# Attention heads' sums through DRAM instead of through TensorE transposes, in a three-stage transformer kernel

**Profile.** How to read it: one execution, slowest core, us unless ns; L and a number is a source line. 1 busy time by engine, 2 the same in 40 slices (tenths; PEclk the granted TensorE clock), 3 DMA queues, 4 the chain that set the end, 5 groups by cost and what they waited for, 6 DMA issues and landing times.

```text
span 2621.6 us, 63604 instructions
## 1 busy us (share of the span) xinstructions
PE 2378.0 (91%) x24940; PEld 929.1 (35%) x24940; DVE 1972.1 (75%) x3260; ACT 2023.4 (77%) x3724; POOL 804.6 (31%) x1083
## 2 busy tenths in 40 slices
PE   4999987888999998999999999999998999999944
PEld 1232314322532543453333333332232532532534
DVE  7887984687688678668788889789998688688310
ACT  1788866777988877777777778788987988988921
POOL 1462432434253251223432312213141031231261
PEclk7899988998999999999999999999999999999967
DMA  6233155435324643533434342301212412412424
GB/s 156 77 101 112 58 144 155 123 96 130 94 63 111 183 125 117 155 96 122 119 110 130 94 127 82 101 19 27 63 27 73 105 35 74 121 36 62 111 76 122
DMA packets 259842, 257.55 MB, mean 98 GB/s; under 512 B 48876, under 2 KB 216620, under 8 KB 255416
## 3 DMA queue, kind: packets, MB, share of 16 engines
q1 hardware_dynamic: 248280, 245.10, 32.5%
q0 software_dynamic: 11264, 8.40, 1.8%
HBM read 189.54 MB, written 76.15 MB: 101 GB/s over the span
## 4 chain that ended last, share of the span: by engine, by line
PE 67%; DVE 16%; issue 5%; DMA 4%; ACT 4%; SPq 3%; POOL 1%; another core or an unknown queue 0%; POOLq 0%; DVEq 0%
PE psum L976 22%; PE psum L903 12%; DVE maxes L1287 11%; PE psum L938 11%; PE psum L959 5%; PE psum L1102 5%; PE psum L1113 4%; ACT probs L1168 3%; PE psum L919 2%; PE psum L1029 2%; DVE biased L1292 2%; DMA neg_max<-max_parts 2%; DMA m_y<-sorted_tokens 1%; SPq L500 1%; PE psum L1052 1%
## 5 line engine op out<-in xcount | busy, mean ns | idle before, releaser
L1168 ACT ACTIVATE probs<-psum 128x512 f32<-128x512 f32 x3072 | 1658.8, 598 | 367.9 <-PE psum L938 199.9
L1287 DVE TENSOR_REDUCE maxes<-psum 128x2 f32<-128x1024 f32 x1216 | 1437.7, 1217 | 361.3 <-PE psum L903 334.8
L976 PE MATMUL psum<-probs,v_ones 128*9 128x256 f32 (+1 forms) x11520 | 951.8, 403 | 0.0
L938 PE MATMUL psum<-q_staged,k_staged 51*128 51x512 bf16 (+1 forms) x3072 | 644.6, 385 | 64.2 <-ACT probs L1168 27.1
L903 PE MATMUL psum<-k_staged,q_staged 48*128 48x512 bf16 x3072 | 614.1, 396 | 74.9 <-DVE maxes L1287 50.0
L1292 DVE CUSTOM_DVE_ANT_0 biased<-psum,strips 128x512 bf16<-128x512 f32 x640 | 412.9, 686 | 119.8 <-PE psum L903 102.4
L689 POOL CAST max_parts<-max_turned 128x32 bf16<-128x32 f32 x96 | 20.1, 209 | 1281.3 <-DVE max_turned L1330 1281.3
L903 PEld LDWEIGHTS psum<-k_staged,q_staged 48*128 48x128 bf16 x3072 | 147.9, 93 | 718.7 <-DVE maxes L1287 363.4
L938 PEld LDWEIGHTS psum<-q_staged,k_staged 51*128 51x128 bf16 (+1 forms) x3072 | 258.6, 95 | 223.0 <-ACT probs L1168 78.2
L976 PEld LDWEIGHTS psum<-probs,v_ones 128*9 128x9 f32 x11520 | 171.2, 88 | 395.3 <-issue 279.2
L959 PE MATMUL psum<-near,ident_b 64*64 64x256 bf16 (+4 forms) x3840 | 148.7, 251 | 0.0
(11 more groups left out here) (156 smaller groups left out, 1558.5 us busy)
## 6 DMA issues: line engine op xcount, KB each, us to landing
m_w<-in_w SPq DMA_DIRECT2D x240, 256.0 KB
near<-bias_near SPq DMA_DIRECT2D x16, 1920.0 KB, 9.7
q_staged<-q_parts SPq DMA_DIRECT2D x96, 192.0 KB
k_staged<-k_parts SPq DMA_DIRECT2D x96, 192.0 KB
strips<-bias_strips SPq DMA_DIRECT2D x16, 1152.0 KB, 5.3
q_parts<-p_part SPq DMA_DIRECT2D x23, 384.0 KB
k_parts<-p_part SPq DMA_DIRECT2D x23, 384.0 KB
bias_cuts<-bias_window SPq DMA_DIRECT2D x64, 120.0 KB
```

What stands on the lines that cost most here:

```text
L938: mm_ = pe.matmul(bank[:, :], k.kst[p][rows_, j // 2, kt * P:(kt + 1) * P], k.qst[p][rows_, j // 2, half * HALF:(half + 1) * HALF], start= ...
L976: last = pe.matmul(heads_bank[32 * j:32 * j + VC, columns], k.v[:, batch_of(u) * KT + kt, u % QUADS * 4 + j, :], probs[:, step % 3 * 4 + j ...
L1168: act.activation(probs[:, step % 3 * 4 + e % 4, :], bank[:, :], ACT.Exp).then_inc(taken, 1)
L1287: dve.reduce_max(maxes[u % 2][:, half, 2 * i:2 * i + 2, t, chunk], slot, AX.X).then_inc(drained, 1)
```

**Timings so far.**

| | before |
|---|---|
| time, median of 3 (range) | 2617.65 us (2616.23 to 2624.62) |
| profiled execution, its time / span of its core | 2623.44 us / 2621.6 us |
| TensorE matmul busy | 2378.0 us, 91% |
| VectorE busy | 1972.1 us, 75% |
| ScalarE busy | 2023.4 us, 77% |
| GpSimd busy | 804.6 us, 31% |
| busy in 1400 to 1700 us (middle stage): PE / DVE / ACT | 294.53 / 254.88 / 234.45 of 300 us |
| busy in 1800 to 2200 us (stage 2): PE / DVE / ACT | 379.22 / 339.30 / 351.88 of 400 us |
| granted TensorE clock over the span | 0.955 |
| chain that ended last | PE 67%, DVE 16%, issue 5%, DMA 4%, ACT 4% |

**Computes.**

```python
def ffn(x):                                   # stages 0 and 2
    x = x + msa(layernorm(x, ln1_w, ln1_b), w_qkv, w_proj)
    return x + moe(layernorm(x, ln2_w, ln2_b), gate_w, gate_b, w1, w2)   # best of 8 experts
def msa(x, w_qkv, w_proj):                    # stage 1: + compute_bias(...) and + b_proj
    q, k, v = heads_of(x @ w_qkv)             # each (B, 16, 1024, 8)
    attn = softmax(einsum('bhnd,bhmd->bhnm', q, k) / sqrt(8))
    y = einsum('bhnm,bhmd->bhnd', attn, v)
    return y.transpose(0, 2, 1, 3).reshape(b, n, 128) @ w_proj
x = x + 0.5 * ffn(layernorm(x))
x = x + attention(layernorm(x))
x = x + 0.5 * ffn(layernorm(x))
```

**Patch.** The copy in `heads_t` is no longer transposed. Four transfers per 8 steps store its rows to DRAM as [9, head, query]. Per batch and half two transfers load them: the values as 128 rows (channel of the head, head) of 512 queries, and the sums, each head's row repeated for its 8 channels. VectorE takes the reciprocal of the whole 128 x 512 tile, GpSimd multiplies 128 x 512, and the product goes straight into the projection, whose weight rows are put in the order (channel, head) on the host. The transposes of heads and of normalised heads, with their banks and their copies on ScalarE, are gone. The reciprocal moves from 7 steps before the turn back to 3 steps before it (last batch: 2 before to 0).

```diff
+        k.heads = [[dram(f"heads{p}_{h}", [VC, H, HALF]) for h in range(2)] for p in range(2)]
...
-    heads = k.sb("heads_tokens", [P, 2, KT, H, VC])
-    heads_recip, heads_norm = k.sb("heads_recip", [P, 4, H]), k.sb("heads_norm", [P, 4, C])
+    values, sums = k.sb("values", [P, HALF]), k.sb("weight_sums", [P, HALF])
...
+    def store_heads(sp, hh):
+        u, half = divmod(hh, 2)
+        block, quad = u // QUADS, u % QUADS
+        sp.wait_ge(heads_sb, hh + 1)
+        if block >= 2 and quad == 0:
+            sp.wait_ge(heads_in, ((block - 2) * 2 + half + 1) * 32)
+        for j in range(4):
+            sp.dma_start(k.heads[block % 2][half][:, quad * 4 + j, :], heads_t[32 * j:32 * j + VC, :]).then_inc(heads_out, 16)
+
+    def load_heads(sp, n, b, h):
+        at, block = output_index[n, b, h], n * B + b
+        sp.wait_ge(heads_out, ((block * QUADS + QUADS - 1) * 2 + h + 1) * 64)
+        if at:
+            sp.wait_ge(heads_normed, at)
+        src = k.heads[block % 2][h]
+        sp.dma_start(values[:, :], src[0:D].rearrange("d h n -> (d h) n")).then_inc(heads_in, 16)
+        sp.dma_start(sums[:, :], bass.AP(src.tensor, D * H * HALF, [[0, D], [HALF, H], [1, HALF]])).then_inc(heads_in, 16)
...
+        if step % KT == 2 and KT < step <= STEPS + 2:
+            store_heads(sp, step // KT - 1)
+        for n, b, h in OUTPUTS:
+            if step == output_step(n, b, h) - (1 if (n, b, h) in LAST else 8):
+                load_heads(sp, n, b, h)
...
     def pool_heads(pool, n, b, h):
-        at, group = output_index[n, b, h], slice(h * 4, h * 4 + 4)
-        sums = heads[:, b % 2, group, :, :]
+        at = output_index[n, b, h]
         pool.wait_ge(heads_recips, at + 1)
         if at:
-            pool.wait_ge(taken, seat[("o_turn", *OUTPUTS[at - 1])] + 1)
-        pool.tensor_tensor(heads_norm[:, :, :].rearrange("p t (h d) -> p t h d", d=D), sums[:, :, :, 0:D],
-                           heads_recip[:, :, :].unsqueeze(3).to_broadcast([P, 4, H, D]),
-                           op=ALU.mult).then_inc(heads_normed, 1)
+            pool.wait_ge(taken, seat[("o_project", *OUTPUTS[at - 1])] + 1)
+        pool.tensor_tensor(ht[:, :], values[:, :], sums[:, :], op=ALU.mult).then_inc(heads_normed, 1)
...
-            if since == (-1 if (n, b, h) in LAST else -6):
+            if since == (0 if (n, b, h) in LAST else -2):
                 pool_heads(pool, n, b, h)
...
-    def pe_heads(pe, hh):
-        bank = open_bank(pe, "heads", *divmod(hh, 2))
-        pe.wait_ge(heads_sb, hh + 1)
-        for t in range(4):
-            last = pe.transpose(bank[:, t * P:(t + 1) * P], heads_t[:, t * P:(t + 1) * P], k.ident[:, :])
-        last.then_inc(scored, 1)
...
-    def pe_output_turn(pe, n, b, h):
-        bank = open_bank(pe, "o_turn", n, b, h)
+    def pe_output_project(pe, n, b, h):
+        bank = open_bank(pe, "o_project", n, b, h)
         pe.wait_ge(heads_normed, output_index[n, b, h] + 1)
-        for t in range(4):
-            last = pe.transpose(bank[:, t * P:(t + 1) * P], heads_norm[:, t, :], k.ident[:, :])
-        last.then_inc(scored, 1)
-
-    def pe_output_project(pe, n, b, h):
-        bank = open_bank(pe, "o_project", n, b, h)
-        pe.wait_ge(taken, seat["o_turn", n, b, h] + 1)
         for t in range(4):
             last = pe.matmul(bank[:, t * P:(t + 1) * P], ht[:, t * P:(t + 1) * P], w_proj[n == 1][:, :],
                              start=True, stop=True)
...
         act.wait_ge(pv, hh * KT + KT)
         if hh:
-            act.wait_ge(scored, seat[("heads", *divmod(hh - 1, 2))] + 1)
+            act.wait_ge(heads_out, hh * 64)
         act.activation(heads_t[:, :], heads_bank[:, :], ACT.Copy).then_inc(heads_sb, 1)
-
-    def act_turned_heads(act, hh):
...
-        act.activation(heads[:, block % 2, half * 4:half * 4 + 4, quad * 4:quad * 4 + 4, :],
-                       bank[:, :].rearrange("p (t j d) -> p t j d", t=4, d=32)[:, :, :, 0:VC],
-                       ACT.Copy).then_inc(taken, 1)
...
-        if since == 0:
-            bank = take(act, "o_turn", n, b, h)
-            act.activation(ht[:, :], bank[:, :], ACT.Copy).then_inc(taken, 1)
...
-        dve.wait_ge(taken, seat["heads", (n * B + b) * QUADS + QUADS - 1, h] + 1)
-        if at:
-            dve.wait_ge(heads_normed, at)
-        dve.reciprocal(heads_recip[:, :, :], heads[:, b % 2, h * 4:h * 4 + 4, :, D]).then_inc(heads_recips, 1)
+        dve.wait_ge(heads_in, (at + 1) * 32)
+        dve.reciprocal(sums[:, :], sums[:, :]).then_inc(heads_recips, 1)
...
-            if step == output_step(n, b, h) - (2 if (n, b, h) in LAST else 7):
+            if step == output_step(n, b, h) - (0 if (n, b, h) in LAST else 3):
                 dve_heads(dve, n, b, h)
...
+    heads_last = lambda m: np.ascontiguousarray(m.reshape(H, D, C).transpose(1, 0, 2).reshape(C, C))
...
-        "mid_qkv": qkv(a["attn_w_qkv"].T), "mid_proj": np.ascontiguousarray(a["attn_w_proj"].T),
+        "mid_qkv": qkv(a["attn_w_qkv"].T), "mid_proj": heads_last(a["attn_w_proj"].T),
```

More of the change, by code:

```diff
@@ L225, in taken_places @@
                 put("exp", u, e)
-        if step % KT == 2 and KT < step <= STEPS + 2:
-            put("heads", *divmod(step // KT - 1, 2))
         for n, b, h in OUTPUTS:
             since = step - output_step(n, b, h)
-            if since in (0, 1):
-                put(("o_turn", "o_project")[since], n, b, h)
+            if since == 1:
+                put("o_project", n, b, h)
             if since in (8, 9) and n != 1:
@@ L263, in stages @@
     heads_sb, heads_recips, heads_normed = k.sem("heads_sb"), k.sem("heads_recips"), k.sem("heads_normed")
+    heads_out, heads_in = k.sem("heads_out"), k.sem("heads_in")
     weights_in, chain = k.sem("weights_in"), k.sem("pool_chain")
@@ L1037, in pe_project_v @@
         last.then_inc(scored, 1)
-    def pe_output_turn(pe, n, b, h):
-        bank = open_bank(pe, "o_turn", n, b, h)
-        pe.wait_ge(heads_normed, output_index[n, b, h] + 1)
-        for t in range(4):
-            last = pe.transpose(bank[:, t * P:(t + 1) * P], heads_norm[:, t, :], k.ident[:, :])
-        last.then_inc(scored, 1)
     def pe_output_project(pe, n, b, h):
         bank = open_bank(pe, "o_project", n, b, h)
-        pe.wait_ge(taken, seat["o_turn", n, b, h] + 1)
+        pe.wait_ge(heads_normed, output_index[n, b, h] + 1)
         for t in range(4):
@@ L1125, in pe_between @@
             since = step - output_step(n, b, h)
-            if since == 0:
-                pe_output_turn(pe, n, b, h)
             if since == 1:
@@ L1208, in act_project_v, with act_output @@
                        ACT.Copy).then_inc(taken, 1)
-    def act_output(act, n, b, h, since):
+    def act_output(act, n, b, h):
         at = output_index[n, b, h]
-        if since == 0:
-            bank = take(act, "o_turn", n, b, h)
-            act.activation(ht[:, :], bank[:, :], ACT.Copy).then_inc(taken, 1)
-        else:
-            bank = take(act, "o_project", n, b, h)
-            if at:
-                act.wait_ge(o_kept, at)
-            act.activation(attended[:, :, :], bank[:, :].rearrange("p (t c) -> p t c", t=4), ACT.Copy).then_inc(taken, 1)
+        bank = take(act, "o_project", n, b, h)
+        if at:
+            act.wait_ge(o_kept, at)
+        act.activation(attended[:, :, :], bank[:, :].rearrange("p (t c) -> p t c", t=4), ACT.Copy).then_inc(taken, 1)
     def act_gate(act, n, b, h, since):
@@ L1237, in act_between @@
             since = step - output_step(n, b, h)
-            if since in (0, 1):
-                act_output(act, n, b, h, since)
+            if since == 1:
+                act_output(act, n, b, h)
             if since in (8, 9) and n != 1:
@@ L1657, in _ @@
                         act_middle(act, step)
-                if step % KT == 2 and KT < step <= STEPS + 2:
-                    act_turned_heads(act, step // KT - 1)
                 act_between(act, step)
@@ L1683, in _ @@
                             pe_middle(pe, step)
-                if step % KT == 2 and KT < step <= STEPS + 2:
-                    pe_heads(pe, step // KT - 1)
                 pe_between(pe, step)
@@ L1748 @@
         "x": a["attn_x"],
-        "mid_qkv": qkv(a["attn_w_qkv"].T), "mid_proj": np.ascontiguousarray(a["attn_w_proj"].T),
+        "mid_qkv": qkv(a["attn_w_qkv"].T), "mid_proj": heads_last(a["attn_w_proj"].T),
         "mid_b_proj": a["attn_b_proj"], "table": a["attn_rel_bias_table"],
-        "ffn_qkv": qkv(a["ffn_w_qkv"]), "ffn_proj": a["ffn_w_proj"],
+        "ffn_qkv": qkv(a["ffn_w_qkv"]), "ffn_proj": heads_last(a["ffn_w_proj"]),
         "ln1": np.stack([a["ffn_ln1_w"], a["ffn_ln1_b"]], 1), "ln2": np.stack([a["ffn_ln2_w"], a["ffn_ln2_b"]], 1),
```

**Forecast.** TensorE was taken to set the pace, with VectorE close behind outside the middle stage. Gain 98 us, less 54 for reciprocals, 5 at the end and 3 for carried maxima: 36 us less, 2582 us, range 2545 to 2618.

**Outcome.** Run time stayed within half a per cent, up by 0.47%.

The kernel takes 2632.4 us after the change (median of 10 runs, 2628.11 to 2641.0) against 2621.43 us before on the same chips. The ratio is 1.0047 with a 95% interval of 1.0034 to 1.0060: slower by 12 us. I had forecast 2582 us. The profiled execution has a span of 2638.3 us, 16.7 us more than before; at 2640.08 us it took 8 us more than the median, so sums over its intervals come out too long by about as much.

A forecast was written before the change was run, and what follows sets the result against it.

The forecast's parts named there:

- The gain of the transposes: All stages: removing 96 + 24 transpose turns frees some 130 us of TensorE at most, of which about 98 us count.
- the middle stage's part: Middle stage: TensorE is nearly always busy, so its third of the removed turns, about 43 us, counts almost whole.
- One sign that VectorE held TensorE up: Outside the middle stage: TensorE waited 0.60 us for VectorE, so only 55 us of the other 87 were taken.
- VectorE as the second limit: Outside the middle stage: VectorE is close behind TensorE, needing 1.22 us per pair of maxima.
- 54 us on the reciprocals: Stalls from 512-column reciprocals of near 4 us: 1.5 us in 8 middle groups, 3 us in 14 outer ones.
- a stall that two filled slots partly hide: At each long reciprocal: two slots TensorE fills ahead hide part, leaving 1.5 us in middle groups, 3 us in outer.
- The transfers: Stores and loads of heads' sums: 5 us at the end and 3 us for carried maxima.
- carried maxima: Outside the end: queue and traffic cost little; 3 us allowed for carried maxima landing later behind the loads.
- The end: Last half waits for store, load and long reciprocal: 7 us more, less 2 us of turns, 5 us.
- The way to the other side: VectorE paces the outer stages, 35 us of their gain counts, each reciprocal's 3.5 us is paid: 2632 us; slower had 0.13.

**Why the prediction was wrong.**

**What made the kernel slower.** Two runs between the kernel before and the kernel after split the change into three parts. With the transposes and their copies removed, no transfers, and a reciprocal over 64 of the 512 columns, the kernel gained 48 us (ratio 0.9817, 0.9801 to 0.9834). Storing and loading the sums took back 15 us (0.9876 with them). Dividing 512 columns instead of 64 on VectorE took back 45 us: the kernel after with 448 columns left undivided ran in 2584.07 us, and the full change in 2632.4 us. These parts add up to the measured +12 us (ratio 1.0047) because each is the difference of two neighbours; what checks the largest of them from outside is the kernel before with a reciprocal of 448 columns added, which took 49 us more. The main cause is therefore the reciprocal: the sums are laid out once per channel, so VectorE inverts every sum eight times over, 3344 ns instead of 544 ns for each of 24 outputs.

**The gain of the transposes was put at 98 us; it measured 48 us.** This is the step that failed. I took 0.66 us of matmuls and 0.42 us of "issue" for each group of four transposes, 130 us in all, of which 98 us were to reach the end. The 0.42 us came from the row of the weight loads, which overlap TensorE's matmuls. The matmul row of the same transposes, line L919, has 62.9 us busy and 0.0 us idle before it. Matmul rows alone give 62.9 + 15.6 = 78.5 us. The traces confirm the smaller size. Cut at the 96 copies of heads' sums, one per 8 steps, they show what an interval that lost one group and nothing else gains: it falls from 30.9 to 30.3 us or from 21.4 to 20.8 us, 0.6 us for a group. My share was too high as well: the 75% that I let through would make 59 us of the 78.5. I had let the middle stage's part, 43 us, through almost whole and a good half of the others'. The profiled executions show 18 us in each of the three stages (818.2 us to 800.2 us in the middle one). One sign that VectorE held TensorE up, 0.60 us of idle time, was also that of a weight load: the matmul row at that moment (1974.42 us) starts 0.10 us behind the end of the one before it.

With 48 for 98 us, 45 for 54 us and 15 for 8 us, the sum goes from 36 us less to 12 us more. This step alone is 50 us of that; the other two misses, 9 us too dear and 7 us too cheap, nearly cancel.

**VectorE as the second limit was seen, and its price came out about right.** I put 54 us on the reciprocals; 45 us were measured in the kernel after and 49 us in the kernel before. The duration was near too: about 4 us guessed from 64 columns, 3.34 us in the trace, 3344 - 544 = 2800 ns for 448 columns, 6.25 ns each. How the price is spread was not right, and that the total fits is in part luck. I had 3 us for each in both outer stages and 1.5 us in the middle one. The profiled executions, with and without the long reciprocal, differ by 9.2 us up to the start of stage 1, 15.2 us in stage 1 and 26.3 us in stage 2, so by about 1.2, 1.9 and 3.8 us for each of 8, 8 and 7 reciprocals. The maxima's reductions take 1215 ns for 1024 columns, 1.2 ns each. The Trainium skill, page "VectorE: DVE Perf Modes", section "First, the fixed hardware budget", says that a reciprocal is an iterative divide with a repeat count of 8, where an addition needs one slice. It gives no time. The trace has a column of the reciprocal at about five times one of a maximum; the repeats themselves no run here shows.

**How it costs was only half seen.** I thought of a stall that two filled slots partly hide. With the same work in four pieces of 128 columns, one per step, the kernel took 2618.15 us, 12 us better than the change and still 33 us above the kernel with 64 columns. So 12 of the 45 us come from the work being in one piece. The other 33 stay when it is cut; some 5 us of them are the end of the kernel, where the reciprocals were not cut, and at most another 5 us lie in stage 0, where the earlier pieces waited for their load. In stage 2 one interval with VectorE busy for 19.13 of 21.40 us took 2.80 us more work and became 2.80 us longer. The next had no more work and became 1.80 us longer, at a mean granted clock of 0.90. So even in pieces the cost is not only VectorE's time.

**The clock is part of the price.** Behind a reciprocal of 3.34 us TensorE waited 3.73 us; the granted clock fell to half (1.2 GHz) while it stood and stayed there for 6.8 us, and a pair of matmuls took 0.61 instead of 0.39 us. That interval has a mean granted clock of 0.87 against 1.00 with the short reciprocal, and grew by 5.30 us for 3.10 us of work. The Trainium skill, page "TensorE: Matmul & The Clock Gate", section "What's actually happening", says that an idle TensorE is gated to half its clock and that activity releases it. The trace agrees: at work again from 2147.09 us, TensorE has its full clock back at 2152.5 us. From the start of stage 1 to the last copy of heads the records show 72 us at the lower level, against 27 us before, 34 us with the short reciprocal and 51 us with the four pieces; with the long reciprocal added to the kernel before they show 68 us. As an estimate from these, the 21 us between one piece and four cost at most half, some 10 us, since half clock is half speed at worst. How many of the 12 us are clock and how many are waiting was not separated. Nor does the lower level come from long reciprocals alone: the run with a short one and late loads, told below, also shows 68 us of it.

**The transfers were put at 8 us (5 at the end, 3 for carried maxima); they measured 15 us.** The end was sized well with the reciprocal in it: from the last copy of heads to the end of the span it took 116.2 us before and 123.3 us after, 7 us more, of which 5.6 us are the long reciprocal and 1.5 us the rest. Nearly all of the 15 us lies ahead of stage 1, where the traces with and without transfers differ by 15.9 us. I had allowed that carried maxima (row maxima that reach the scores through DRAM) land behind the loads' traffic, and had counted some 3 us for a landing. In fact one queue issues both, in order, and a load waits in it until the heads' stores have landed: 3.0 us ahead of the first load, after the stores of a projection's parts had been issued in between, and 8.0 us ahead of the second. At the first the maxima were ready at 246.88 us and issued at 250.54 us, and TensorE waited 5.33 us ahead of its matmuls, against 2.18 us without transfers. The two intervals around the first two loads take 26.1 us each with transfers and 20.7 and 20.4 us without: 11 of the 15 us.

With the loads two steps later those two took 23.8 and 20.9 us, but the whole kernel became slower by 30 us: VectorE stood 32 us more waiting for the late loads, with the maxima behind it. In the ten intervals of stages 1 and 2 where it stood, 25.1 us together, 30.4 us were lost. With the reciprocal and the multiplication moved as well, the waits were gone and so was the loss in seven of the ten, but the kernel still stayed 17 us above the one with the loads in place, mostly because the multiplication then queued behind other work on GpSimd and TensorE waited for it, in the three others. So the order of the queue explains the loss at the first loads; that it explains all of the 15 us is not shown.

**The way to the other side.** I had written down 2632 us as the time if VectorE paced the outer stages and each reciprocal's 3.5 us were paid in full. That the time came out to the microsecond is chance: the sum had 78 us of gain and 84 us of reciprocals, where 48 and 45 were measured.

**What to carry to other kernels.**

Take the gain of removing work from an engine from its own busy and idle row, never from the idle time of weight loads that run beside it. Before work moves to the second-busiest engine, look at its busy share in the stretch where the work lands, and not over the whole: in the one stretch looked at here, at 90%, added work came out one for one or worse, while the 70.5 us added over the whole kernel cost 49. A piece longer than the buffered lead can cost more than its length (5.30 us for 3.10). Two rules follow from this that no run here tested on a kernel with a right result: keep costly operations such as a reciprocal on the compact layout and repeat the result, and put no wait for a landing ahead of a latency-critical transfer in one issuing queue.

**What the runs showed of the hardware that I had not expected.**

- VectorE's reciprocal costs 6.25 ns per column: 544 ns for 64, 944 ns for 128, 2939 ns for 448 (with bf16 output too), 3344 ns for 512.
- Time in which VectorE only waits, with the maxima behind it, costs its full length or more: the ten intervals of stages 1 and 2 with 25.1 us of such waits were 30.4 us longer.
- The same four stores of 18 KB had landed 1.2 us after the last of them was issued at the end of the kernel (the load goes out at 2518.09 us), and 8.0 us after it in stage 0.
- GpSimd's multiplication of 128 x 512 took 1076 ns on the strided tiles with broadcast reciprocals before, and 1265 ns on three plain tiles after.
